# Joint first layer: a two-input normalisation, the routing's turns two steps further back, and PSUM banks of their own for the last piece

## What was changed

Three edits, all in `first_layer`.

1. `normalise` and `token_normalise` become `scalar_tensor_tensor`: the mean stays a per-token scalar, and the reciprocal root comes in as a second tensor input, broadcast along the 128 channels. Both tensor inputs lie in SBUF.
2. The turns of the routing move back in the lists of odd bodies: `take_tokens` from slot 2 (ahead of attention's other steps) to slot 3 (behind them), `route` from the head of slot 3 to that of slot 5, `turn_weights` from the head of slot 9 to the end of it. DVE's and ACT's steps of the routing move with them, `weights` from slot 8 to slot 9. The units that share a bank with a turn now wait at `u == 12` where it was 11.
3. The last piece turns through A_BANK (tokens) and D_BANK (logits, weights), where attention is over; the last two pieces return through D_BANK. There `gate_up` no longer waits for the turn (`c.k + 2 < NI`).

```diff
+        def token_bank(c):
+            return A_BANK if c.k == NI - 1 else G_BANK
+        def weight_bank(c):
+            return D_BANK if c.k == NI - 1 else U_BANK
+        def back_bank(c):
+            return D_BANK if c.k >= NI - 2 else U_BANK
...
@@ ACT: run(..., odd)
-                      {0: [gates(9)], 2: [("R", modulate_tokens)], 3: [gates(11), ("R", router_exp)],
-                       6: [gates(13)], 9: [gates(15), ("R", store_weights)]},
+                      {0: [gates(9)], 3: [gates(11)], 6: [gates(13)], 9: [gates(15)], 10: [("R", store_weights)]},
                       {0: [spread("U", 13)], 1: [gates(10), spread("U", 14)], 2: [spread("U", 15)],
-                       4: [gates(12), spread("U", 16)], 7: [gates(14)], 10: [gates(16)],
+                       3: [("R", modulate_tokens)], 4: [gates(12), spread("U", 16)], 5: [("R", router_exp)],
+                       7: [gates(14)], 10: [gates(16)],
...
@@ PE: gate_up
-                    if u == 11 and c.k + 1 < NI:
+                    if u == 12 and c.k + 2 < NI:
                         pe.wait_ge(e_read, c.x * E_STEPS + E_STEPS + 1)
...
-                    if u == 15 and c.k + 1 < NI:
+                    if u == 15 and c.k + 2 < NI:
                         pe.wait_ge(e_read, c.x * E_STEPS + E_STEPS + 3)
...
@@ PE: turn_weights
-                hold(pe, up_done, UNITS, c + -1, 15)
+                if weight_bank(c) == U_BANK:
+                    hold(pe, up_done, UNITS, c + -1, 15)
...
@@ PE: run(..., odd)
-                      {0: [G[9]], 1: [U[9]], 2: [("R", take_tokens), Y[8]], 3: [G[11], ("R", route)], 4: [U[11]],
-                       5: [Y[10]], 6: [G[13]], 7: [U[13]], 8: [Y[12]], 9: [G[15], ("R", turn_weights)], 10: [U[15]],
-                       11: [Y[14]]},
-                      {0: [Y[7]], 1: [G[10]], 2: [U[10]], 3: [Y[9]], 4: [G[12]], 5: [U[12]], 6: [Y[11]], 7: [G[14]],
-                       8: [U[14]], 9: [Y[13]], 10: [G[16]], 11: [U[16]]}))
+                      {0: [G[9]], 1: [U[9]], 2: [Y[8]], 3: [G[11]], 4: [U[11]], 5: [("R", route), Y[10]], 6: [G[13]],
+                       7: [U[13]], 8: [Y[12]], 9: [G[15]], 10: [U[15]], 11: [Y[14]]},
+                      {0: [Y[7]], 1: [G[10]], 2: [U[10]], 3: [Y[9], ("R", take_tokens)], 4: [G[12]], 5: [U[12]],
+                       6: [Y[11]], 7: [G[14]], 8: [U[14]], 9: [("R", turn_weights), Y[13]], 10: [G[16]],
+                       11: [U[16]]}))
...
@@ DVE: normalise, and token_normalise alike
-                    n = nc.vector.tensor_scalar(y[:, k, :], x[:, bass.ds(b.x * TB + k, 1), :].rearrange("p a d -> p (a d)"),
-                                                mv[:, k, 0:1], rstd[:, k:k + 1], ALU.subtract, ALU.mult)
+                    n = nc.vector.scalar_tensor_tensor(y[:, k, :], x[:, b.x * TB + k, :], mv[:, k, 0:1],
+                                                       rstd[:, k:k + 1].to_broadcast([P, D]), ALU.subtract, ALU.mult)
...
@@ DVE: run(..., odd)
-                      {1: [hidden(9)], 3: [("R", logits)], 4: [hidden(11)], 6: [("R", top_eight)], 7: [hidden(13)],
-                       8: [("R", weights)], 9: [("R", take_weights)], 10: [hidden(15)]},
-                      {0: [("R", token_statistics), ("R", moments)], 1: [("R", token_normalise)], 2: [hidden(10)],
-                       4: [("R", softmax)], 5: [hidden(12)], 6: [("R", replace_six)], 7: [("R", chosen)],
-                       8: [hidden(14)], 10: [("U", take_gate)], 11: [hidden(16)]}))
+                      {1: [("R", token_statistics), ("R", moments), hidden(9)], 4: [hidden(11)], 5: [("R", logits)],
+                       6: [("R", softmax)], 7: [hidden(13), ("R", top_eight)], 8: [("R", chosen)], 9: [("R", weights)],
+                       10: [hidden(15)]},
+                      {1: [("R", token_normalise)], 2: [hidden(10)], 5: [hidden(12)], 7: [("R", replace_six)],
+                       8: [hidden(14)], 9: [("R", take_weights)], 10: [("U", take_gate)], 11: [hidden(16)]}))
```

More of the change, by code:

```diff
@@ L576, in modulate_tokens @@
                 for k in range(HALVES):
-                    a = nc.scalar.activation(e_hT[:, c.k % 2, k * L:(k + 1) * L], ps[:, G_BANK, k * L:(k + 1) * L],
+                    a = nc.scalar.activation(e_hT[:, c.k % 2, k * L:(k + 1) * L], ps[:, token_bank(c), k * L:(k + 1) * L],
                                              ACT.Identity, bias=sbb[:, k:k + 1], scale=cb[:, k:k + 1])
@@ L817, in value @@
                         pe.wait_ge(e_read, c.x * E_STEPS + 3)
-                    if u == 11 and c.k + 1 < NI:
+                    if u == 12 and c.k + 2 < NI:
                         pe.wait_ge(e_read, c.x * E_STEPS + E_STEPS + 2)
-                    if u == 15 and c.k + 1 < NI:
+                    if u == 15 and c.k + 2 < NI:
                         pe.wait_ge(e_read, c.x * E_STEPS + E_STEPS + 3)
-                    if u == 6:
+                    if u == 6 and c.k + 1 < NI:
                         hold(pe, e_added, 1, c, 0)
@@ L841, in return_tokens @@
                 pe.wait_ge(sum_read, c.x + 1)
-                if c.k + 1 < NI:
+                if back_bank(c) == U_BANK:
                     pe.wait_ge(up_done, c.x * UNITS + UNITS + 6)
+                elif c.k + 1 < NI:
+                    pe.wait_ge(e_read, NI * E_STEPS)
                 else:
-                    pe.wait_ge(up_done, c.x * UNITS + UNITS)
+                    pe.wait_ge(e_added, c.x)
                 for k in range(K):
-                    mm = nc.tensor.transpose(ps[:, U_BANK, k * P:(k + 1) * P], e_yo[:, k * P:(k + 1) * P], ident[:])
+                    mm = nc.tensor.transpose(ps[:, back_bank(c), k * P:(k + 1) * P], e_yo[:, k * P:(k + 1) * P], ident[:])
                 mm.then_inc(e_back, 1)
@@ L852, in take_tokens @@
                 pe.wait_ge(e_y_done, c.x + 1)
-                hold(pe, gate_read, UNITS, c + -1, 11)
+                if token_bank(c) == G_BANK:
+                    hold(pe, gate_read, UNITS, c + -1, 12)
+                else:
+                    pe.wait_ge(v_read, B)
+                    pe.wait_ge(nT_read, B)
                 for k in range(K):
-                    mm = nc.tensor.transpose(ps[:, G_BANK, k * P:(k + 1) * P], e_y[:, k, :], ident[:])
+                    mm = nc.tensor.transpose(ps[:, token_bank(c), k * P:(k + 1) * P], e_y[:, k, :], ident[:])
                 mm.then_inc(e_full, 1)
@@ L862, in route @@
                 pe.wait_ge(e_read, c.x * E_STEPS + 1)
-                hold(pe, up_done, UNITS, c + -1, 11)
+                if weight_bank(c) == U_BANK:
+                    hold(pe, up_done, UNITS, c + -1, 12)
+                else:
+                    pe.wait_ge(d_read, B * D_STEPS)
                 for k in range(K):
-                    mm = nc.tensor.matmul(ps[:, U_BANK, k * E0:(k + 1) * E0], e_hT[:, c.k % 2, k * P:(k + 1) * P], wr[:],
+                    mm = nc.tensor.matmul(ps[:, weight_bank(c), k * E0:(k + 1) * E0], e_hT[:, c.k % 2, k * P:(k + 1) * P], wr[:],
                                           start=True, stop=True)
@@ L872, in turn_weights @@
                 pe.wait_ge(e_comb, c.x + 1)
-                hold(pe, up_done, UNITS, c + -1, 15)
+                if weight_bank(c) == U_BANK:
+                    hold(pe, up_done, UNITS, c + -1, 15)
                 for k in range(K):
-                    mm = nc.tensor.transpose(ps[0:E0, U_BANK, k * P:(k + 1) * P], sel[:, k, :], ident[:])
+                    mm = nc.tensor.transpose(ps[0:E0, weight_bank(c), k * P:(k + 1) * P], sel[:, k, :], ident[:])
                 mm.then_inc(e_full, 1)
@@ L1008, in _ @@
             wide = [P, K, E0]
-            lg = ps[:, U_BANK, 0:K * E0].rearrange("p (k e) -> p k e", e=E0)
             def token_statistics(c):
@@ L1027, in token_normalise @@
                 for k in range(K):
-                    n = nc.vector.tensor_scalar(e_y[:, k, :], x[:, bass.ds(c.x * K + k, 1), :].rearrange("p a d -> p (a d)"),
-                                                e_mv[:, k, 0:1], e_rstd[:, k:k + 1], ALU.subtract, ALU.mult)
+                    n = nc.vector.scalar_tensor_tensor(e_y[:, k, :], x[:, c.x * K + k, :], e_mv[:, k, 0:1],
+                                                       e_rstd[:, k:k + 1].to_broadcast([P, D]), ALU.subtract, ALU.mult)
                 n.then_inc(e_y_done, 1)
@@ L1035, in logits @@
                 v.wait_ge(e_full, c.x * E_STEPS + 2)
+                lg = ps[:, weight_bank(c), 0:K * E0].rearrange("p (k e) -> p k e", e=E0)
                 nc.vector.tensor_reduce(mx[:], lg, AX_X, ALU.max).then_inc(dve_e, at.up())
@@ L1097, in take_weights @@
                 hold(v, w_stored, 16, c + -1, 0)
-                nc.vector.tensor_copy(wT[:, c.k % 2], ps[0:E0, U_BANK, :]).then_inc(e_read, 1)
+                nc.vector.tensor_copy(wT[:, c.k % 2], ps[0:E0, weight_bank(c), :]).then_inc(e_read, 1)
             def take_gate(c):
@@ L1106, in token_residual @@
                 xs = x[:, bass.ds(c.x * K, K), :]
```

(2 more changed lines are left out.)

## What the kernel has to compute

```python
h = _layernorm(x) * (1 + ca) + sa
x = x + ga * _L0_attn_ref(h, ...)      # 16 heads of 8 channels, rotary, causal softmax
h = _layernorm(x) * (1 + cb) + sb
x = x + gb * _L0_ffn_ref(h, ...)       # 32 experts of width 64 and a shared one of width 128
...
router_logits = xf @ router_weight.T
routing_weights = softmax(router_logits)
_, top_idx = top_k(routing_weights + e_score_bias, 6)
top_w = take_along_axis(routing_weights, top_idx)
top_w = top_w / clip(top_w.sum(), 1e-12)
out = einsum('teh,te->th', y, combine) + shared_out
```

## Baseline

| | us |
|---|---|
| three runs | 1283.36, 1289.72, 1293.84 (median 1289.72) |
| profiled execution, device time | 1287.22 |
| its span, first to last instruction | 1285.5 |

### Profiler output for the unedited kernel

How to read it: one execution, slowest core, us unless ns; L and a number is a source line. 1 busy time by engine, 2 the same in 40 slices (tenths; PEclk the granted TensorE clock), 3 DMA queues, 4 the chain that set the end, 5 groups by cost and what they waited for, 6 DMA issues and landing times. The chain is left out here.

```text
span 1285.5 us, 24265 instructions
## 1 busy us (share of the span) xinstructions
PE 1022.1 (80%) x9107; PEld 599.1 (47%) x9153; DVE 862.4 (67%) x1909; ACT 526.2 (41%) x959; POOL 553.1 (43%) x604
## 2 busy tenths in 40 slices
PE   3687789998999998989989895798888989744230
PEld 2333444443444444444434342587777877634120
DVE  5566677777868877767565653599888988466122
ACT  0024344444454444444544342476566655311110
POOL 4436445456446553543443345443233330016436
PEclk9998779898999999999999898589999999855575
DMA  4774535345354443442513130522332231041232
GB/s 123 213 145 96 124 97 112 84 117 137 65 130 110 112 98 94 107 99 61 168 50 98 39 120 8 186 85 87 98 88 76 90 102 52 2 132 35 77 111 79
DMA packets 88002, 125.51 MB, mean 98 GB/s; under 512 B 10634, under 2 KB 56640, under 8 KB 84176
## 3 DMA queue, kind: packets, MB, share of 16 engines
q1 hardware_dynamic: 67024, 86.50, 26.7%
q10 hardware_dynamic: 18816, 34.09, 9.2%
q0 software_dynamic: 2048, 3.37, 0.9%
HBM read 92.10 MB, written 32.25 MB: 97 GB/s over the span
## 5 line engine op out<-in xcount | busy, mean ns | idle before, releaser
L521 POOL TENSOR_TENSOR a_gw<-a_half,a_wb 128x512 f32<-128x512 f32 x128 | 163.3, 1276 | 300.0 <-ACT a_half L594 249.3
L549 ACT ACTIVATE a_pr<-ps 128x512 f32<-128x512 f32 x192 | 114.9, 599 | 188.1 <-PE ps L677 187.8
L1116 DVE SCALAR_TENSOR_TENSOR a_up<-a_th,ps 128x512 f32<-128x512 f32 x136 | 93.2, 685 | 114.2 <-PE ps L825 112.7
L963 DVE TENSOR_REDUCE a_nmax<-ps 128x2 f32<-128x512 f32 (+1 forms) x192 | 130.4, 683 | 35.9 <-PE ps L688 35.5
L834 PE MATMUL ps<-a_hm,e_wd 128*128 128x512 f32 x272 | 149.4, 632 | 0.7 <-DVE a_hm L1122 0.7
L812 PE MATMUL ps<-a_e_hT,e_wg 128*128 128x512 f32 x272 | 149.5, 632 | 0.0
L825 PE MATMUL ps<-a_e_hT,e_wu 128*128 128x512 f32 x272 | 147.7, 625 | 0.0
L594 ACT ACTIVATE a_half<-ps 128x512 f32<-128x512 f32 x136 | 81.2, 597 | 143.4 <-PE ps L812 143.4
L1669 POOL TENSOR_TENSOR a_prod<-a_q,a_kp 128x768 f32<-128x768 f32 (+1 forms) x32 | 53.4, 1691 | 110.9 <-PE ps L1877 107.4
L1122 DVE TENSOR_TENSOR a_hm<-a_up,a_gw 128x512 f32<-128x512 f32 x128 | 94.7, 740 | 7.2 <-PE ps L834 2.7
L677 PE MATMUL ps<-a_qs,a_ks 51*128 51x256 bf16 (+1 forms) x512 | 80.3, 261 | 9.3 <-DVE a_nmax L963 2.7
(11 more groups left out here) (262 smaller groups left out, 2100.0 us busy)
## 6 DMA issues: line engine op xcount, KB each, us to landing
a_wb<-e_wT_d ACTq DMA_DIRECT2D x128, 256.0 KB, 3.2
a_gw<-a_gd_d SPq DMA_DIRECT2D x16, 1024.0 KB, 4.9
a_qs<-a_terms_d SPq DMA_DIRECT2D x32, 384.0 KB, 5.5
a_ks<-a_terms_d SPq DMA_DIRECT2D x32, 384.0 KB, 6.6
a_gd_d<-a_gc SPq DMA_DIRECT2D x64, 132.0 KB, 2.4
a_terms_d<-a_parts SPq DMA_DIRECT2D x32, 192.0 KB, 2.2
a_terms_d<-a_parts SPq DMA_DIRECT2D x32, 128.0 KB, 2.1
a_terms_d<-a_parts SPq DMA_DIRECT2D x32, 64.0 KB, 1.8
```

Source lines behind the costliest of these rows:

```text
L521: nc.gpsimd.tensor_tensor(gw[:, par], half[:, par], wb[:, (u - 1) % RING], ALU.mult).then_inc(weighted, 1)
L549: nc.scalar.activation(dst, src, ACT.Exp).then_inc(exp_done, 1)
L963: nc.vector.tensor_reduce(dst, src, AX_X, ALU.max, negate=True).then_inc(m_read, 1)
L1116: nc.vector.scalar_tensor_tensor(up[:, par], th[:, par], 1.0, ps[:, U_BANK], ALU.add, ALU.mult).then_inc(up_done, 1)
```

## On the chip

The kernel now needs 1.2% less time.

The changed kernel takes 1274.9 us in the median of 9 runs (1269.3 to 1281.3), the kernel before 1291.5 in 9 runs beside it (1280.0 to 1298.5): a ratio of 0.988, 95% interval 0.984 to 0.992. That is 1.2% faster (0.8 to 1.6%), and 1274 us had been predicted. The profiled execution took 1274.11 us, with a span of 1272.4 where it was 1285.5: 13.1 less.

What follows compares the result with a forecast made beforehand. PE was taken to bound the layer, busy 77.3 of 80 us. Terms of -32.5 and +19.5 made -13, from the profiled execution's 1287.2 to 1274 us; own range 1266 to 1281, overall range 1257 to 1284.

Steps and rivals of the forecast that it cites:

- The late tokens: PE's seven waits of take_tokens for normalised tokens all go once it moves behind some 6.5 us of work: -17.4 us.
- -2.0: At slot 7, with softmax out of slot 4, DVE is in time again and PE's 0.41 us waits go.
- The half clock: Six half-clock stretches behind the routing waits, each losing PE 1.7 us, go with those waits: -10.2 us.
- The new wait at slot 3: Scores of slot 3 wait for late maxima: 1.5 us in pieces 4 and 5, 0.2 in pieces 1 to 3; +3.6.
- The weights: New PE waits at turn_weights in pieces 0 to 6, and for U[15] in pieces 1 to 3: +10.8 us.
- the +1.3: The two-input form still waits for POOL and runs slightly longer, seen by PE in some ten places: +1.3 us.
- the first rival: The two-input form of both normalisations doesn't wait for POOL: 15 us more gain, 1259 us; chance 0.12.
- -2.9 + 3.8: Last piece: the shared-bank wait for unit 14's up goes (-2.9), but the routing chain makes PE wait (+3.8).
- The weights as the holder of PE: Late weights on DVE hold PE at turn_weights, 4.8 us per piece, 24 us more: 1298 us; chance 0.13.
- the wait that only changes its name: At slots 1 to 3 DVE sets the pace, maxima as late as tokens were: 1293 us, likelier 1283; chance 0.13.

Runs made afterwards that it cites:

- the swap: On the changed kernel, weigh(8) put ahead of split_rest on GpSimd at the end of the even bodies; ratio 0.988 (0.983 to 0.992) against before.
- the weights earlier: On the changed kernel, DVE's weights step put in slot 8 ahead of hidden(14), in place of slot 9; 1266.6 us, ratio 0.983 against before.
- the tokens behind the maxima: On the changed kernel, only token_normalise moved behind the maxima of slot 2 on DVE; ratio 0.981 (0.977 to 0.985) against before.
- both: On the changed kernel, DVE's weights step in slot 8 and token_normalise behind the maxima of slot 2; ratio 0.970 (0.966 to 0.974) against before.

## Looking back

### Why the prediction was right, point by point

- **The late tokens and edit 2 as their cure: right.** -17.4 in the sum, and no wait of `take_tokens` is left. The five waits of 0.41 us at slot 7 (-2.0) are gone too.
- **The half clock: right but for one of six.** I took off six stretches, and there are five fewer, -8.5. I had counted piece 4's as recovered and it only moved, from 487.8 to 478.8, behind the wait at slot 1; pieces 1, 2 and 7 lost one of two each, pieces 5 and 6 their only one. The count is that of one execution: the trace with edit 1 undone has two in place of five, the one with edit 1 alone eight in place of ten.
- **The new wait at slot 3: right as a mechanism, hidden in one of two places.** In piece 4 PE resumed at slot 1 at 477.19 (T), and DVE's timeline there has

```profile
481.28 2.89 DVE L1046 SCALAR_TENSOR_TENSOR a_e_y<-x,a_e_mv,a_e_rstd 128x128 f32<-128x128 f32 x4
484.09 0.68 DVE L982 TENSOR_REDUCE a_nmax<-ps 128x4 f32<-128x512 f32 x1
```

so the tokens ended at 484.17 and these maxima at 484.77: T + 7.0 and T + 7.6, where T + 6.9 and T + 7.6 had been worked out. PE should have come at T + 6.2, and with the clock up it comes at T + 6.4 (484.63 less the wait of 1.28, with edit 1 undone); the half clock made it T + 7.8. In piece 5 the clock stays up, and the wait is there:

```profile
565.44 0.27 PE L653 MATMUL ps<-a_mask,identb 128*128 128x256 bf16 x1 [1.33 <-DVE a_nmax L982]
```

Of the +3.6 this 1.3 is what came.

- **The weights: right within 2 us.** Forecast 0.9 for piece 0, 1.4 x 5, 1.5, and 0.45 x 3 for `U[15]`, 10.8 in all; PE's rows show 0.2, then 1.36 four times and 2.2, 0.9, and 0.2 x 3, which is 9.3. The last piece waits 3.3 (3.8 forecast), with a half-clock stretch behind.
- **Edit 1: right that it frees nothing, wrong that it costs.** I added 0.07 us per instruction; undisturbed the two forms take 347 and 343 ns for `a_y`, 337 and 334 for `a_e_y`, and the medians of `a_y` differ by 0.02 and 0.04 us. I count the +1.3 as 0; the ratios can't resolve so little. The rule that I drew, that the number of SBUF inputs decides, isn't the whole of it either: a `tensor_scalar` has one tensor input and is lengthened just as much, from 343 to 1192 ns. "Advanced Engine Details and Errata" of the Trainium skill (section VectorE Performance Modes) names only two-port Vector instructions beside GpSimd; read by its letter that is the first rival, against which stands the 1.002 of the edit alone. "SBUF — State Buffer" of the Trainium skill, section Who interferes with whom, lets a Vector instruction with two SBUF inputs contend with a GpSimd instruction that reads SBUF. The medians agree with it: 1236 and 1196 ns for the two-input `a_y`, 347 undisturbed.
- **Edit 3: the total right, the owner wrong.** -2.9 + 3.8 was the net of the last piece (13.7 - 1 - 7.7 - 1 is 4.0 rather than 3.8; 3.3 came). Undoing edit 3 showed the same long wait with shared banks; its own part is the 0.7 us of two small waits.

With the measured terms the sum is -17.4 - 8.5 - 2.0 - 2.9 + 1.3 + 9.3 + 3.3 = -16.9, and the layer measures -17.4; one trace on either side can't vouch for an agreement that close. The forecast of -13 met the span's 13.1 partly by luck: the terms were 4 us too low, and the untouched rest of that execution gave 4 back (1.5 ahead of the layer, 2.8 behind). The 1274 met the median by the same luck: it was counted from an execution 4.3 us below the median of the nine. By the ratio, -15 (10 to 21), both fit.

Two rivals are settled. The form free of POOL is refuted, by its rows and by the edit alone. The weights as the holder of PE was right on the mechanism: they cost 12 us of waits in this kernel, and all of the gain when they come a step later. The third, the wait that only changes its name, was there under the half clock: where the clock stayed up slot 3 waited 1.3, and 1.8 as soon as slot 1 waited less.

### What to carry to other kernels

When a step of a chain is moved back on the waiting engine, look at what the producer's order puts ahead of the *next* consumer: here the tokens stood ahead of the maxima on DVE and the weights behind them, and two moves in DVE's order took another 1.8% off, more than the change itself. A wait that a slow stretch hides is not gone: removing the one ahead of it brings it out, so such waits are worth removing together; the swap gave 0 us, the weights earlier 7 to 8, the tokens behind the maxima 7 to 9, these two together 22. Nor does a slow stretch ahead of a wait cost what it loses: in piece 4 slot 3 began 7.7 us after slot 1 with the clock up and 7.8 with 3.4 us of half clock between. And where a form of instruction is chosen to dodge another engine, read the line's median beside a busy neighbour first; moving the instruction by half a slot did what the form couldn't.

### What was not expected of the hardware

- The same wait of 2.0 us at the same place was followed by 3.4 us at 1.2 GHz in four pieces of four (changed, and with edit 3 undone), in three (tokens moved), in two (weights earlier) and in one (both, and with edit 1 undone, where every engine has the order of the changed kernel). One wait's length doesn't decide it, and these runs don't say what does.
- A `scalar_tensor_tensor` with two inputs in SBUF, one of them a broadcast of one column, takes no longer alone than a `tensor_scalar` over the same 128x128: 347 and 343 ns at the least.
- A two-input operation of 128x128 on DVE is 0.29 us when POOL is idle and 1.16 when a POOL `tensor_tensor` of 1.26 us started 0.25 us earlier; eight of eight were at 291 to 293 ns once they were moved half a slot.
